# Rows of B and C of a state space layer repeated over the partitions through HBM by DMA, instead of by matmuls and ScalarE copies

**Trace summary.** One profiled execution on the slowest core, in us unless ns is written; L12 is line 12 of the kernel. 1 busy time (PEld: TensorE's weight loads), 2 busy tenths in 40 slices (PEclk: granted clock), 3 DMA queues, 4 the chain that ended last, 5 costly groups with the idle time before them and its releaser, 6 DMA issues. The chain is left out here.

```text
span 3143.1 us, 29372 instructions
## 1 busy us (share of the span) xinstructions
PE 2609.8 (83%) x8784; PEld 1417.0 (45%) x8784; DVE 1883.2 (60%) x3513; ACT 1345.7 (43%) x2833; POOL 1307.9 (42%) x1229
## 2 busy tenths in 40 slices
PE   2888988897888988888888988889788898889654
PEld 1444544454444544454444544445444554445312
DVE  3333478635785358744686457863587546764485
ACT  3333355343544345433554435543454435444341
POOL 0333356332563327533473425633275334643241
PEclk9888988897888979889897989889798898879855
DMA  6002000201002010020001100020100200001000
GB/s 265 21 14 79 28 21 14 71 13 35 14 14 72 11 35 21 7 79 26 21 14 54 33 31 21 14 72 11 35 21 7 79 25 21 14 26 57 5 0 3
DMA packets 34836, 110.21 MB, mean 35 GB/s; under 512 B 3169, under 2 KB 12385, under 8 KB 33761
## 3 DMA queue, kind: packets, MB, share of 16 engines
q1 hardware_dynamic: 34656, 108.08, 10.2%
HBM read 97.45 MB, written 10.62 MB: 34 GB/s over the span
## 5 line engine op out<-in xcount | busy, mean ns | idle before, releaser
L1310 POOL TENSOR_SCALAR work<-work 128x128 f32<-128x128 f32 (+3 forms) x512 | 382.0, 763 | 507.9 <-DVE work L1120 507.9
L1337 POOL TENSOR_TENSOR work<-work 128x512 f32<-128x512 f32 x264 | 338.5, 1282 | 510.0 <-ACT work L901 483.0
L828 ACT ACTIVATE work<-bank,work 128x128 f32<-128x128 f32 (+3 forms) x512 | 266.9, 524 | 593.6 <-DVE work L1112 591.0
L560 PE MATMUL bank<-work 64*128 64x128 f32 (+3 forms) x1024 | 496.0, 571 | 15.7 <-ACT work L828 15.0
L1112 DVE TENSOR_REDUCE work<-bank 128x1 f32<-128x128 f32 (+3 forms) x512 | 237.9, 486 | 347.2 <-PE bank L561 346.9
L1211 DVE TENSOR_TENSOR work<-work,bank 128x512 f32<-128x512 f32 x256 | 175.9, 687 | 450.0 <-PE bank L683 450.0
L1295 POOL TENSOR_TENSOR work_b<-work_b 128x512 f32<-128x512 f32 x256 | 300.4, 1185 | 190.6 <-ACT work_b L787 101.0
L1011 DVE TENSOR_TENSOR_SCAN work_b<-work_b 128x512 f32<-128x512 f32 x256 | 351.1, 1372 | 38.8 <-ACT work_b L795 25.4
L392 PE MATMUL bank<-xT_h_a,workr 128*128 128x512 f32 x784 | 329.6, 420 | 0.0
L1303 POOL TENSOR_TENSOR work<-work 128x512 f32<-128x512 f32 x128 | 227.8, 1780 | 230.5 <-DVE work L1106 230.1
L575 PE MATMUL bank<-ident_r,work 128*128 128x128 f32 x1280 | 203.1, 293 | 118.6 <-ACT work L836 109.6
(11 more groups left out here) (208 smaller groups left out, 4368.3 us busy)
## 6 DMA issues: line engine op xcount, KB each, us to landing
workr<-wqk_split SPq DMA_DIRECT2D x64, 512.0 KB, 3.3
workr<-wg_low SPq DMA_DIRECT2D x24, 704.0 KB, 4.3
work<-in_wd SPq DMA_DIRECT2D x24, 704.0 KB, 4.1
workr<-wu_low SPq DMA_DIRECT2D x32, 512.0 KB, 3.6
wqk_split<-workr SPq DMA_DIRECT2D x16, 256.0 KB, 10.8
work<-in_wg SPq DMA_DIRECT2D x1, 2112.0 KB, 16.4
work<-in_wu SPq DMA_DIRECT2D x1, 2112.0 KB, 21.4
wg_low<-workr SPq DMA_DIRECT2D x2, 1056.0 KB, 4.1
```

What stands on the lines that cost most here:

```text
L560: mm(o, q_rot[r, p % 2, rows], k_rot[r, p % 2, 0:N], start=True, stop=False)
L828: ac(prob[:, n % 2, PROB_OFF[qb]:PROB_OFF[qb] + N], o[:, c0:c0 + N], ACT.Exp, bias=nmax[:, un % 8:un % 8 + 1], accum_out=rsum[:, un % 8:un ...
L1310: Q.tensor_scalar(a, a, rinv[:, c:c + 1], 0.0, ALU.mult, ALU.add).then_inc(sem["norm_done"], 1)
L1337: Q.tensor_tensor(hid[:, j % NHID, :], sg[:, j % 2, :], su, ALU.mult).then_inc(sem["act1_done"], 1)
```

**Timings so far.**

- median of 3 runs: 3170.23 us
- profiled execution: 3143.1 us (span of core 0)
- mean granted TensorE clock: 0.860 of full speed
- PE busy: 2609.8 us (83%)
- DVE busy: 1883.2 us (60%)
- ACT busy: 1345.7 us (43%)
- POOL busy: 1307.9 us (42%)
- DMA: 110.21 MB, 35 GB/s on average

**Reference program.**

```python
def _L1_attn_ref(x, W_in, conv_w, conv_b, W_xproj, W_dt, b_dt, A_log, D, W_out):
    D_MODEL, D_STATE, D_CONV, EXPAND = (128, 16, 4, 2)
    ...
    x_conv = jax.nn.silu(conv.transpose(0, 2, 1) + conv_b)
    ssm_in = x_conv @ W_xproj.T
    dt_raw = ssm_in[..., :1]
    B_ssm = ssm_in[..., 1:1 + d_state]
    C_ssm = ssm_in[..., 1 + d_state:]
    delta = jax.nn.softplus(dt_raw @ W_dt.T + b_dt)
    A = -jnp.exp(A_log)
    deltaA = jnp.exp(delta[..., None] * A)
    deltaB_u = delta[..., None] * B_ssm[:, :, None, :] * x_conv[..., None]
    def step(h, inp):
        dA, dBu, c = inp
        h = dA * h + dBu
        y = jnp.einsum('bds,bs->bd', h, c)
        return (h, y)
    ...
    y = ys.transpose(1, 0, 2) + x_conv * D
    y = y * jax.nn.silu(z)
    return y @ W_out.T
```

**Modification.** The projection's 32 rows of B and C are copied from PSUM to SBUF, stored to a tensor of 32 x 512 values in HBM, and each row is then loaded by one DMA that repeats it over the 128 partitions, into the same Bs and Cs. The 32 matmuls and 32 ScalarE copies of a turn go. The row for delta, which a matmul also spread, is computed on all partitions at once by two accumulating matmuls with its weight column repeated. The SyncE queue, which issued all eight loads of attention weights (wqk) at the start of a turn, now issues four of them there and the others among the row loads. The steps of lane B move one slot forward (the softplus too).

```diff
-        bc_r = piece(S, dt=F32R, lane="B")
+        bc = laneB.yT
...
+        bc_rows = nc.dram_tensor("bc_rows", (2 * DS, S), F32, kind="Internal").ap()
...
-        SPREAD, DECAY, SCAN, READ, SUM = 7, 8, 9, 10, 11
-        SUMMED = 42
+        DECAY, SCAN, READ, SUM = 7, 8, 9, 10
+        SUMMED = 41
...
-                        for p in range(NP):
-                            if p >= 2:
-                                sp.wait_ge(sem["proj_made"], 4 * (p - 1))
-                            sp.dma_start(wqk[:, p % 2, :, :].bitcast(F32), wqk_split[p]).then_inc(sem[f"wqk{p % 2}"], 16)
+                    def load_wqk(p):
+                        if p >= 2:
+                            sp.wait_ge(sem["proj_made"], 4 * (p - 1))
+                        sp.dma_start(wqk[:, p % 2, :, :].bitcast(F32), wqk_split[p]).then_inc(sem[f"wqk{p % 2}"], 16)
+                    def load_state(s, which):
+                        if which == 0:
+                            if s >= 2:
+                                sp.wait_ge(sem["dBu_done"], NI * (s - 1))
+                            dst, name = Bs, "Bs_in"
+                        else:
+                            if s >= 2:
+                                sp.wait_ge(sem["hc_done"], NI * (s - 1))
+                            dst, name = Cs, "Cs_in"
+                        row = DS * which + s
+                        sp.dma_start(dst[:, s % 2, :], bc_rows[row:row + 1, :].broadcast_to([P, S])).then_inc(sem[f"{name}{s % 2}"], 16)
+                    def slot(k):
+                        if not B:
+                            return
+                        if k == 1:
+                            sp.wait_ge(sem["bc_done"], 1)
+                            sp.dma_start(bc_rows, bc[0:2 * DS, :]).then_inc(sem["bc_out"], 16)
+                            sp.wait_ge(sem["bc_out"], 16)
+                            sp.wait_ge(sem["conv_done"], NI)
+                            for s in range(2):
+                                load_state(s, 0)
+                                load_state(s, 1)
+                        if k % 2 and 2 <= (k - DECAY + 3) // 2 < DS:
+                            load_state((k - DECAY + 3) // 2, 0)
+                        if k % 2 and 2 <= (k - READ + 3) // 2 < DS:
+                            load_state((k - READ + 3) // 2, 1)
+                    if A:
+                        for p in range(4):
+                            load_wqk(p)
+                    for n in range(H):
+                        for k in range(3 * n, 3 * n + 3):
+                            slot(k)
+                        if A and n % 2 and n <= 7:
+                            load_wqk(n // 2 + 4)
...
-                    def spread_row(row):
-                        return mm(bk[5][:, :], pick_r[:, row:row + 1].broadcast_to([P, P]), bc_r[:, :], start=True, stop=True)
-                    def spread_dt():
+                    def project_dt():
+                        wx = sm("wx").rearrange("p (i n) -> p i n", n=64)
                         pe.wait_ge(sem["sz_done"], NI)
-                        pe.wait_ge(sem["bc_done"], 2)
-                        spread_row(2 * DS).then_inc(sem["dt_made"], 1)
-                    def spread(m):
-                        if m == 0:
-                            pe.wait_ge(sem["xs_done"], NI)
-                        else:
-                            pe.wait_ge(sem["spread_kept"], m)
-                        spread_row(m // 2 + (DS if m % 2 else 0)).then_inc(sem["spread_made"], 1)
+                        for i in range(NI):
+                            last = mm(bk[5][:, :], wx[:, i, 2 * DS:2 * DS + 1].broadcast_to([P, P]), u[:, i, :],
+                                      start=(i == 0), stop=(i == NI - 1))
+                        last.then_inc(sem["dt_made"], 1)
                     def sum_states(s):
+                        if s == 0:
+                            pe.wait_ge(sem["bc_done"], 1)
...
+                            project_dt()
                         if k == SUMMED + 1:
                             out_proj()
...
-                        m = k - SPREAD
-                        if 0 <= m < NU:
-                            s = m // 2
-                            act.wait_ge(sem["spread_made"], m + 1)
-                            if m % 2 == 0:
-                                if s >= 2:
-                                    act.wait_ge(sem["dBu_done"], NI * (s - 1))
-                                if s == 0:
-                                    act.wait_ge(sem["conv_done"], NI)
-                                dst = Bs
-                            else:
-                                if s >= 2:
-                                    act.wait_ge(sem["hc_done"], NI * (s - 1))
-                                dst = Cs
-                            ac(dst[:, s % 2, :], bk[5][:, :], ACT.Copy).then_inc(sem["spread_kept"], 1)
                         m = k - DECAY
...
-                            V.tensor_copy(bc_r[0:64, :], bk[7][0:64, :]).then_inc(sem["bc_done"], 1)
-                            dve.wait_ge(sem["bc_done"], 1)
-                            V.tensor_tensor(bc_r[64:128, :], bk[7][0:64, :], bc_r[0:64, :].bitcast(F32), ALU.subtract).then_inc(sem["bc_done"], 1)
-                        if k == 2:
+                            V.tensor_copy(bc[0:2 * DS, :], bk[7][0:2 * DS, :]).then_inc(sem["bc_done"], 1)
                             dve.wait_ge(sem["dt_made"], 1)
                             for i in range(NI):
                                 V.tensor_scalar(xs[:, i, :], bk[5][:, :], sm("wdt")[:, i:i + 1], sm("bdt")[:, i:i + 1], ALU.mult, ALU.add)\
                                  .then_inc(sem["xs_done"], 1)
...
-                            dve.wait_ge(sem["spread_kept"], 2 * s + 2)
+                            dve.wait_ge(sem[f"Cs_in{s % 2}"], 16 * (s // 2 + 1))
...
+                                dve.wait_ge(sem["bc_out"], 16)
                                 V.tensor_copy(y1, hc[:, 1, :]).then_inc(sem["y1_done"], 1)
...
-                            pool.wait_ge(sem["spread_kept"], 2 * s + 1)
+                            pool.wait_ge(sem[f"Bs_in{s % 2}"], 16 * (s // 2 + 1))
```

More of the change, by code:

```diff
@@ L55 @@
     ("alog", NI * DS), ("dskip", NI), ("wout", NI * D)])
-ONCE, NONCE = columns([("eye", P), ("mask", P), ("sel", 1024), ("pick", 33), ("gate", E), ("wr", E2)])
+ONCE, NONCE = columns([("eye", P), ("mask", P), ("sel", 1024), ("gate", E), ("wr", E2)])
 PART_OFF = [0, 512, 1024, 896]
@@ L84, in layers_kernel @@
         ident_r, mask_r = sb("ident_r", [P, P], F32R), sb("mask_r", [P, P], F32R)
-        pick_r = sb("pick_r", [P, 33], F32R)
         sel_r = sb("sel_r", [P, 1024], F32R)
@@ L283, in _ @@
                         dve.wait_ge(s0["once_in"], 16)
-                        for t, name in ((ident_r, "eye"), (mask_r, "mask"), (pick_r, "pick"), (sel_r, "sel"), (gate_h, "gate")):
+                        for t, name in ((ident_r, "eye"), (mask_r, "mask"), (sel_r, "sel"), (gate_h, "gate")):
                             nc.vector.tensor_copy(t[:, :], on(name))
@@ L303, in layers_kernel @@
             x0_used lg_made lg_exp comb_turned comb_ask combT_done g_made u_made silu_done u_kept act1_done c_made hid_done down_made
-            xz_made xin_done sz_done conv_done u_done xp_made bc_done dt_made xs_done sp_exp sp_w1 sp_ln delta_done
-            spread_made spread_kept dA_done dBu_done scan_done hc_done y_made y1_done y2_done out_made
+            xz_made xin_done sz_done conv_done u_done xp_made bc_done bc_out dt_made xs_done sp_exp sp_w1 sp_ln delta_done
+            Bs_in0 Bs_in1 Cs_in0 Cs_in1 dA_done dBu_done scan_done hc_done y_made y1_done y2_done out_made
             l2_made l2_exp l2_ask p2_ask p2_turned pT2_done up2_made relu_done p2_made h2_done down2_made""".split()
@@ L460, in slot @@
                             xproj()
-                        if k == 2:
-                            spread_dt()
+                            project_dt()
                         if k == SUMMED + 1:
@@ L468, in slot @@
                             sum_states((k - SUM) // NI)
-                        if 0 <= k - SPREAD < NU:
-                            spread(k - SPREAD)
                     def out_proj():
                         pe.wait_ge(sem["y2_done"], NI)
-                        pe.wait_ge(sem["spread_kept"], NU)
+                        pe.wait_ge(sem["xs_done"], NI)
                         wout = sm("wout").rearrange("p (i n) -> p i n", n=D)
@@ L761, in slot @@
                             return
-                        if k == 3:
+                        if k == 2:
                             act.wait_ge(sem["xs_done"], NI)
@@ L766, in slot @@
                             ac(cb, ca, ACT.Exp, scale=-1.0).then_inc(sem["sp_exp"], 1)
-                        if k == 5:
+                        if k == 4:
                             act.wait_ge(sem["sp_w1"], 1)
@@ L993, in slot @@
                                  .then_inc(sem["xs_done"], 1)
```

(5 more changed lines are left out.)

**Forecast.** No engine alone was taken to bound the mixed head stages, where TensorE and VectorE wait on each other; VectorE was busy in the last turn. 3170 - 49 (saved work) + 5 (clock) = 3126 us, range 3065 to 3180.

**Outcome.** The edit cost 2.1% of the run time.

The changed kernel takes 3240.88 us (median of 4 runs, 3234.6 to 3243.05), the kernel before 3166.91 us in the same comparison: a ratio of 1.021, 95% interval 1.0157 to 1.0262. The change costs some 74 us; whether that is more than 2% the interval leaves open. The forecast was 3126 us, range 3065 to 3180.

The account below looks back on a forecast made before the run.

Parts of the forecast that it names:

- The saved TensorE work: Head stage of seven mixed turns: removed spread matmuls give back 7 us per turn, 49 us in all; 25 us upper bound.
- An emptier TensorE may be granted less: Rival inside the mixed-turn sum: with less TensorE work the granted clock may fall; 5 us taken off, no separate chance.
- The row loads are hidden: Double buffering hides row loads behind states of 11 us in mixed turns, and nearly behind about 4.4 us in the last.
- The way to slower that the forecast named: Row loads land in 10.8 us; last-turn states 6 us longer, about 95 us; 3230 us; slower by over 2% given 0.09.
- The last turn stays as it is: Last turn: VectorE busy 36.3 of 40 us, so the removed work is off the path; counted 0.

**Why the prediction was wrong.**

**The step that failed.** The forecast was 3126 us, 3065 to 3180, and 3240.9 us were measured. The forecast added up what the removed matmuls and copies give back and took 5 us off for the clock; it put the other part of the change, that the steps of the state space layer (lane B) stand one slot earlier among the attention heads (lane A), at nothing without a reason. That shift, in a program with less TensorE work, is what made the kernel slower.

**What the kernel does with the change.** The kernel slowed from 3167 to 3241 us because the 16 TensorE sums of each turn moved one slot earlier in TensorE's program while the spread matmuls, which copied the rows of B and C over the partitions, went out of it; the stage of attention heads then settles into a cycle in which TensorE is at half clock for 13.6 of 30.7 us. With only these sums put one slot later, the changed kernel takes 3128.5 us: 112 us less, and 1.1% less than the kernel before (ratio 0.9891, 0.9838 to 0.9943). With the sums left early and matmuls that nobody reads in the place of the spreads it takes 3171.4 us.

The cycle is two heads long, since a head has three slots of the program and a state of lane B takes two. Windows along one cycle of the changed kernel, cut where the granted clock changes (busy us by engine, granted clock, DMA share, GB/s):

```profile
1664.40:1681.50 17.10, 13.01 (x58) 7.21 (x55) 13.39 (x19) 8.08 (x20) 8.19 (x8) 1.00 0.14 48
1681.50:1695.10 13.60, 12.28 (x27) 4.95 (x27) 8.48 (x12) 3.48 (x10) 9.45 (x9) 0.50 0.19 59
```

The same with all steps of lane B in their old slots:

```profile
1640.50:1661.00 20.50, 16.19 (x71) 8.38 (x71) 18.46 (x23) 9.37 (x22) 13.37 (x11) 1.00 0.18 61
1661.00:1667.80 6.80, 6.80 (x12) 3.14 (x12) 4.97 (x9) 2.19 (x7) 5.45 (x7) 0.50 0.19 51
```

17.1 + 13.6 = 30.7 us against 20.5 + 6.8 = 27.3 us. Counted in full-speed time, a half-clock microsecond as half a microsecond, both cycles are 23.9 us (17.1 + 6.8, and 20.5 + 3.4). So in this cycle the 3.4 us are, by this count, the clock. With only the sums later, two cycles, now 51.2 us together, have 41.0 us at full clock:

```profile
1611.30:1631.80 20.50, 16.03 (x72) 8.57 (x71) 17.68 (x23) 9.82 (x26) 14.39 (x14) 1.00 0.27 89
1631.80:1635.20 3.40, 3.40 (x8) 1.96 (x7) 3.40 (x5) 1.65 (x4) 2.01 (x2) 0.50 0.09 34
1635.20:1655.70 20.50, 16.99 (x74) 8.96 (x72) 18.36 (x25) 8.22 (x22) 15.79 (x15) 1.00 0.19 59
1655.70:1662.50 6.80, 4.97 (x11) 2.86 (x11) 6.80 (x9) 3.25 (x7) 4.16 (x3) 0.50 0.27 77
```

The same count over a whole mixed stage, its length from the first to the last exponential times its clock: 196.9 x 0.861 = 169.5 us before, 213.6 x 0.776 = 165.8 us with the change, and 197.7 x 0.836 = 165.3 us with only the sums later, in a common turn of each. So the 16 us that the sums' place costs a stage are all clock by this count. With all steps of lane B back it is 202.0 x 0.797 = 161.0 us: the stage is 12 us shorter than with the shift, and only a part of that is the clock, since the full-speed time is 5 us less too; what else the order saves there was not looked into. With 32 unread matmuls a turn it is 203.4 x 0.849 = 172.7 us: more work and still 10 us shorter.

The two levels of the clock are 1.2 and 2.4 GHz. Before the clock fell, TensorE was busy 13.01 of 17.10 us in the slow cycle and 16.19 of 20.50 us in the other, 76% and 79%. Before it rose it was busy 12.28 of 13.60 us and all 6.80 us. The Trainium skill, page "TensorE: Matmul & The Clock Gate", section "What's actually happening", says that the throttled state is the default and that activity releases it, between 1.2 and 2.4 GHz. The trace agrees: matmuls on constant data that nothing reads, put where the spreads stood, raised the clock of the stage from 0.78 to between 0.83 and 0.86 (32 a turn) and to between 0.87 and 0.91 (64), and the time fell from 3241 us to 3171 and 3151 us. With all steps of lane B back, 32 of them raised it too, from about 0.80 to 0.82, but there the time rose by 13 us, from 3143 to 3156 us: a higher clock pays only where it gives back more than the added work takes.

What one misplaced sum does is seen in the program order of an even head (counted from 0), in which TensorE also weighs the values (L609) between the third and the fourth block of scores. The timeline of the changed kernel (start us, us, engine, line, [idle before, releaser]):

```profile
1689.47 0.47 PE L580 MATMUL bank<-mask_r,ident_r 128*128 128x128 f32 x1
...
1689.74 2.02 PE L476 MATMUL bank<-work_b,ident_r 128*128 128x512 f32 x2
...
1690.45 1.58 DVE L1012 TENSOR_TENSOR_SCAN work_b<-work_b 128x512 f32<-128x512 f32 x1
...
1691.68 4.07 PE L609 MATMUL bank<-work 128*64 128x512 f32 x16
...
1691.96 0.66 DVE L1021 TENSOR_TENSOR work_b<-work_b 128x512 f32<-128x512 f32 x1
...
1695.68 1.12 PE L579 MATMUL bank<-work 64*128 64x512 f32 x2
...
1697.10 0.69 DVE L1114 TENSOR_REDUCE work<-bank 128x1 f32<-128x512 f32 x1 [4.48 <-PE bank L580]
```

L476 is the sum, 2.02 us at half clock, and it stands ahead of the weighing, 4.07 us at half clock; the fourth block of scores comes after both, and VectorE's maximum of it (L1114), with no more than a scan and a read (L1012, L1021) to do before, waits 4.48 us. With the sum one slot later:

```profile
1638.42 2.38 PE L609 MATMUL bank<-work 128*64 128x512 f32 x16
...
1639.44 2.04 DVE L1012 TENSOR_TENSOR_SCAN work_b<-work_b 128x512 f32<-128x512 f32 x1 [0.35 <-POOL work_b L1297]
...
1640.73 1.12 PE L579 MATMUL bank<-work 64*128 64x512 f32 x2
...
1641.41 1.69 DVE L1021 TENSOR_TENSOR work_b<-work_b 128x512 f32<-128x512 f32 x1
...
1642.84 1.02 PE L476 MATMUL bank<-work_b,ident_r 128*128 128x512 f32 x2
...
1643.02 0.68 DVE L1114 TENSOR_REDUCE work<-bank 128x1 f32<-128x512 f32 x1
```

The weighing is at full clock, 2.38 us; VectorE is still in its read when the scores are made and waits for nothing; the sum stands behind the transposes. That a sum in that place stretches the wait is seen; that it also holds the half-clock stretch there is argued, not shown alone, because order and clock were not separated further.

**Point by point.**

- *The saved TensorE work gives a quarter to a third of 25 us per mixed turn back, 7 us a turn and 49 us in all.* Mis-sized, and not what made the kernel slower. By the count above a stage at the old clock would be 4 us shorter. With all steps of lane B back the change gives 22 us in all (3165.5 to 3143.3 us), with only the sums back 35 us (3163.5 to 3128.5 us). That less TensorE work is a gain or nothing does not hold in general: in the kernel before, the spreads cut from 512 to 64 columns, with every copy and wait kept, took the time from 3168 to 3220 us.
- *The steps of lane B move one slot forward.* This was in the description of the change and in no term of the sum. It is the missing term and the largest: with all steps back the same change takes 3143.3 us, 98 us less than with the shift, and 0.6% less than before (0.9901 to 0.9976); with TensorE's sums alone back, 3128.5 us. That this is near the 3126 us of the forecast is partly luck, since its two terms do not hold one by one.
- *An emptier TensorE may be granted less, 5 us.* The right mechanism, and much too small. The stage took 213.6 us at a clock of 0.776, that is 166 us of full-speed time, where before it was 196.9 us at 0.861, or 170 us. An estimate from these: the stage at the old clock would be 166/0.861 = 193 us, 4 us shorter than before, and the lower clock adds 21 us to it. So one turn loses 21 us by the clock, where 5 us were allowed for all seven. With only the sums back the same estimate gives 165.3/0.861 = 192 us against 197.7 us, 6 us a turn: so much the lower clock costs without the sums' shift, and the shift adds the other 15 us.
- *The row loads are hidden.* Right, though two terms of the reasoning were off: a state took 9.0 us in most mixed turns before and 10.0 us after, not 11 us, since the states do not fill the whole stage, and 6.0 us in the last turn, not 4.4 us. The loads land in 3.2 us, and with 28 of 32 loads of a turn left out the kernel took 3236.5 us. The way to slower that the forecast named, loads that land after 10.8 us, did not occur; the time it gave, 3230 us, is near the measured one for another reason.
- *The last turn stays as it is.* Right: 187 us before, 185 us after.

**What to carry to other kernels.**

Where TensorE is busy some 85% of a stage and its granted clock changes back and forth, price a change by the clock that it leaves: compare stages of one profile that ran at different clocks (here 196.9 us at 0.861 and 207.0 us at 0.810, before anything was changed) before work taken away is booked as a gain. A diff that renumbers slots moves every instruction of that lane against the other one; look for the instruction that now stands ahead of one for which another engine waits, and time the change with the old numbers as well. Work that is off the path can be a cheap probe: when unread matmuls make a kernel faster, the clock is part of the answer, and the stage's length times its clock, with and without them, says how large a part.

**What the runs showed of the hardware that was not expected.**

TensorE is granted half its clock for parts of a stage in which the longest gap between its matmuls is 2.4 us (the changed kernel's, 1538 to 1751 us): in the cycle shown it was busy 76% of the 17.1 us ahead of the fall. In one order of the program, 32 unread matmuls of 128x512 per turn made the kernel 70 us faster (3241 to 3171 us), and 32 more another 20 us (3151 us); in another order the first 32 cost 13 us (3143 to 3156 us). A DMA that repeats a row of 2 KB over 128 partitions, 256 KB, lands in 3.2 us, close to the 3.3 us of a plain load of 512 KB.
